# Scatters in two groups of four, a last query in two parts, and a first mask in two halves

## What was changed

The scatters of a sequence are issued as four (tiles 0 and 1) where all eight stood, and four (tiles 2 and 3) at the end of GpSimd's turn, behind the S_mid products; the wait for their landing moves from the end of a turn to just before the next overwriting of their source rows. The eviction of the last query (b = 7) is split into chunks 0 and 1 and chunks 2 to 7, and the first scores wait for the first part alone. States 4, 5 and 6, which stood between the query evictions, come behind them. The first mask of a sequence is applied in two halves, one PSUM bank each, and the first output matmuls wait for the first half alone.

```diff
 def scores(i, c):                                        # TensorE
-        pe.wait_ge(q_ready, i * 8 + 8)
+        pe.wait_ge(q_start_ready, i + 1)
 def outputs(i, c):
-    pe.wait_ge(a_ready, i * NC + c + 1)
+    if c == 0:
+        pe.wait_ge(a_half_ready, i + 1)
+    else:
+        pe.wait_ge(a_ready, i * NC + c + 1)
     if c >= 2:
+        pe.wait_ge(q_ready, i * 8 + 8)
...
     for h in range(2):
+        if c == 0 and h == 1:
+            pe.wait_ge(a_ready, i * NC + 1)
 def query(j, b):                                         # VectorE
+    for part in [slice(0, NC)] if b + 1 < PAIRS * R else [slice(0, 2), slice(2, NC)]:
...
+        if part == slice(0, 2):
+            ins.then_inc(q_start_ready, 1)
+    ins.then_inc(q_ready, 1)
 def queries_and_states(j, merging):
-        c = b + 2 if merging is not None else b
-        if 2 <= c < NC - 1:
-            state(j, c)
+        if 0 < b < 3:
+            state(j, b + 1)
+    for c in range(4, NC - 1):
+        state(j, c)
 def mask(i, c):
+    for heads in [slice(0, 1), slice(1, 2)] if c == 0 else [slice(0, 2)]:
...
+        if heads == slice(0, 1):
+            ins.then_inc(a_half_ready, 1)
+    ins.then_inc(a_ready, 1)
 def turn(i, routed, more):                               # GpSimd
     if more:
         norm_apply(i + 1)
     if routed:
+        if not at_start(i - 1):
+            scattered_all(i - 2)
         router_norm(i - 1)
...
     if routed:
-        scatter(i - 1)
+        ready_to_scatter(i - 1)
+        for t in range(2):
+            for n in range(2):
+                scatter(t, n)
     if more:
         residual(i, 2)
-with pool.Fori(1, S - 1) as i:
-    turn(i, True, True)
-    mids(i + 1, i)
-    scattered_all(i - 1)
+def turn_and_mids(i):
+    turn(i, True, True)
+    mids(i + 1, i)
+    for t in range(2, NT):
+        for n in range(2):
+            scatter(t, n)
+turn_and_mids(1)
+with pool.Fori(2, S - 1) as i:
+    turn_and_mids(i)
 turn(S - 1, True, False)
+for t in range(2, NT):
+    for n in range(2):
+        scatter(t, n)
```

More of the change, by code:

```diff
@@ L293, in build @@
         q_ready = sem("q_ready")
+        q_start_ready = sem("q_start_ready")
+        a_half_ready = sem("a_half_ready")
         kJ_psum = sem("kJ_psum")
@@ L1112, in query @@
                 dve.wait_ge(q_psum, j * 8 + b + 1)
[L1113 to L1116, removed]
+                for part in [slice(0, NC)] if b + 1 < PAIRS * R else [slice(0, 2), slice(2, NC)]:
+                    ins = v.scalar_tensor_tensor(
+                        out=qT[:, b // R, part, b % R, :],
+                        in0=four[b % 4].rearrange("p (n c) -> p n c", c=C)[:, part, :],
+                        scalar=0.0, in1=grow[:, b // R, :].rearrange("p (n c) -> p n c", c=C)[:, part, :],
+                        op0=ALU.max, op1=ALU.mult)
+                    if part == slice(0, 2):
+                        ins.then_inc(q_start_ready, 1)
+                ins.then_inc(q_ready, 1)
             def state(j, c):
@@ L1149, in mask @@
                 half = slice(c % 2 * R * C, (c % 2 + 1) * R * C)
[L1150 to L1153, removed]
+                for heads in [slice(0, 1), slice(1, 2)] if c == 0 else [slice(0, 2)]:
+                    n = heads.stop - heads.start
+                    ins = v.tensor_tensor(
+                        aT[:, c % 2, heads, :].rearrange("p h (r c) -> p h r c", c=C),
+                        pS[:, heads, half].rearrange("p h (r c) -> p h r c", c=C),
+                        wide(causal.unsqueeze(1).unsqueeze(1), P, n, R, C), ALU.mult)
+                    if heads == slice(0, 1):
+                        ins.then_inc(a_half_ready, 1)
+                ins.then_inc(a_ready, 1)
             def head_norm(i, c, last=False):
@@ L1528, in copy_rows, with ready_to_scatter @@
                 settle(pool)
-            def scatter(i):
+            def ready_to_scatter(i):
                 pool.wait_ge(tail_ready, i * 2 + 2)
@@ L1534, in scatter @@
                 settle(pool)
[L1535 to L1539, removed]
+            def scatter(t, k):
+                g.indirect_dma_start(out=xs_dram, in_=x1n[:, k, t, :], in_offset=None,
+                                     out_offset=bass.IndirectOffsetOnAxis(ap=rowi[:, k, t:t + 1], axis=0))\
+                    .then_inc(scattered, 16)
             def scatter_last(n, tiles):
```

## The program it belongs to

```python
x = x + layernorm(attn(layernorm(x)))      # 16 query heads, 4 key heads, D = 64
x = x + layernorm(ffn(layernorm(x)))       # 8 experts, top 2, F = 512

# attn, per head:  q = relu(x Wq), k = relu(x Wk), v = x Wv, g = log_sigmoid(x Wg1 Wg2 + b) / 16
S_t = exp(g_t)[:, None] * S_{t-1} + k_t (outer) v_t
o_t = (q_t * D ** -0.5) @ S_t               # then a norm per head, and Wo

# ffn:  logits = x router_w.T + router_b;  gates = softmax(top 2 of logits)
out += (silu(x gate_w[e]) * (x up_w[e])) @ down_w[e] * gate[e]     # rows that chose e
```

## The kernel as it stood

| | |
|---|---|
| median of 3 runs | 1340.28 us (1336.64 to 1340.6) |
| profiled execution | 1339.43 us, its span 1337.6 us |
| TensorE matmuls busy | 1195.0 us, 89% of the span |
| VectorE, ScalarE, GpSimd busy | 58%, 48%, 41% |
| chain that ended last | TensorE 72%, VectorE 11%, issue 9% |
| scores of a sequence, first to first (406.97 to 461.65 us) | 54.7 us |
| one query eviction on VectorE | 0.68 us |
| one state on VectorE (two instructions) | 0.46 us |
| one mask on VectorE | 0.68 us |
| one S_mid product on GpSimd | 0.62 us |
| TensorE's idle time at the state updates, 200 to 800 us | 38.3 us in 52 gaps |

### Profiler output for the unedited kernel

One profiled execution on the slowest core, in us unless ns is written; L12 is line 12 of the kernel. 1 busy time (PEld: TensorE's weight loads), 2 busy tenths in 40 slices (PEclk: granted clock), 3 DMA queues, 4 the chain that ended last, 5 costly groups with the idle time before them and its releaser, 6 DMA issues.

```text
span 1337.6 us, 29226 instructions
## 1 busy us (share of the span) xinstructions
PE 1195.0 (89%) x8910; PEld 962.3 (72%) x8910; DVE 771.7 (58%) x2380; ACT 641.0 (48%) x1653; POOL 551.7 (41%) x686
## 2 busy tenths in 40 slices
PE   7998988989889898898998988948999999999895
PEld 4876857658577585675766857737899998998872
DVE  5676766767667676676676766752333333333327
ACT  3753646437355374463643646323444444443336
POOL 2244354444544445435444454242333333333226
PEclk9998999999999999999999999968999999999998
DMA  6001010010100101101001010033311111111335
GB/s 258 9 25 33 8 39 16 24 32 12 35 19 21 32 18 30 32 8 35 18 26 32 8 32 16 21 135 102 111 47 49 47 48 47 47 47 47 107 139 207
DMA packets 59675, 67.49 MB, mean 50 GB/s; under 512 B 6896, under 2 KB 49664, under 8 KB 59264
## 3 DMA queue, kind: packets, MB, share of 16 engines
q1 hardware_dynamic: 48720, 41.10, 9.8%
q0 software_dynamic: 8448, 17.45, 4.0%
q10 hardware_dynamic: 2480, 8.61, 1.9%
HBM read 37.98 MB, written 29.15 MB: 50 GB/s over the span
## 4 chain that ended last, share of the span: by engine, by line
PE 72%; DVE 11%; issue 9%; ACT 4%; DMA 3%; POOL 1%; DVEq 0%; another core or an unknown queue 0%; POOLq 0%; ACTq 0%; SPq 0%
PE pO L761 9%; PE pO L594 8%; PE pO L599 6%; PE pW L627 5%; PE pA L578 5%; PE pA L752 4%; PE pA L753 4%; PE pA L552 4%; PE pJ L753 4%; PE pJ L752 4%; PE pT L610 3%; PE pO L563 3%; DVE qT L1113 2%; PE pJ L627 2%; PE pJ L512 2%
## 5 line engine op out<-in xcount | busy, mean ns | idle before, releaser
L1605 POOL DMA_INDIRECT expert_out<-y,tail x136 | 130.6, 960 | 263.8 <-ACT y L1020 236.6
L871 ACT ACTIVATE sq<-pO 128x512 f32<-128x512 f32 x128 | 75.9, 593 | 252.1 <-PE pO L594 203.9
L594 PE MATMUL pO<-vJ,aT 128*128 128x128 f32 x1024 | 140.8, 280 | 14.0 <-DVE aT L1150 14.0
L594 PEld LDWEIGHTS pO<-vJ,aT 128*128 128x128 f32 x1024 | 125.5, 191 | 35.0 <-issue 32.2
L1537 POOL DMA_INDIRECT expert_rows<-x1n,rowi x120 | 117.5, 979 | 63.5 <-issue 43.8
L761 PE MATMUL pO<-wdown_sb,vJ 128*128 128x128 f32 x1088 | 134.4, 277 | 0.0
L1157 DVE TENSOR_REDUCE ss<-sq 128x8 f32<-128x512 f32 x128 | 87.0, 679 | 78.1 <-ACT sq L871 76.5
L761 PEld LDWEIGHTS pO<-wdown_sb,vJ 128*128 128x128 f32 x1088 | 128.5, 194 | 0.0
L1405 DVE TENSOR_TENSOR vJ<-pA,kJ 128x256 f32<-128x256 f32 x136 | 57.5, 425 | 109.1 <-ACT kJ L1009 108.7
L599 PE MATMUL pO<-S_mid,qT 128*128 128x128 f32 x896 | 118.3, 275 | 0.0
L599 PEld LDWEIGHTS pO<-S_mid,qT 128*128 128x128 f32 x896 | 109.1, 192 | 0.0
(11 more groups left out here) (234 smaller groups left out, 2442.5 us busy)
## 6 DMA issues: line engine op xcount, KB each, us to landing
xt<-expert_rows SPq DMA_DIRECT2D x69, 130.0 KB
xa<-x SPq DMA_DIRECT2D x16, 256.0 KB, 2.7
xr<-x SPq DMA_DIRECT2D x16, 256.0 KB, 2.9
after_attention<-x SPq DMA_DIRECT2D x16, 256.0 KB
arena<-after_attention ACTq DMA_DIRECT2D x8, 512.0 KB
expert_rows<-zeros SPq DMA_DIRECT2D x8, 390.0 KB
expert_out<-y,tail POOLq DMA_INDIRECT x136
wgate_sb<-wgate SPq DMA_DIRECT2D x1, 2048.0 KB, 9.8
```

Of the source, the lines that this page charges most:

```text
L594: last = mm(o[:, g, h, :, :], aT[:, c % 2, h, g * P:(g + 1) * P], vJ[:, c, h, :], start=(h == 0 and g == 0), stop=(c == 0), skip_group_che ...
L1605: g.indirect_dma_start(out=ys_dram, in_=y[:, k, :], in_offset=None, out_offset=bass.IndirectOffsetOnAxis(ap=tail[:, k, 1:2].bitcast(U32), ...
```

## Expected

TensorE was taken to bound the attention stage, losing most per sequence at the state updates; 1340 - 81 (updates and queries) + 35 (waiting for normalised rows) = 1294 us, range 1266 to 1324.

## Measured

Run time went down by 4.2%.

| | before | after |
|---|---|---|
| median | 1339.22 us (1336.64 to 1340.6) | 1282.3 us (1281.28 to 1282.86) |
| ratio | | 0.9576, 95% interval 0.9559 to 0.9594 |
| profiled execution's span | 1337.6 us | 1280.7 us |
| TensorE matmuls busy | 1195.0 us | 1162.9 us |
| mean granted TensorE clock | 0.961 | 0.978 |

The median of before here has one run more than the one ahead of the prediction. A turn, the stretch from one sequence's first outputs to the next one's, is 3.92 us shorter; over 14 routed turns that is 55 us of the 57.

The account below looks back on a forecast made before the run.

Parts of the forecast that it names:

- the gain at the state matmuls: TensorE's state updates and the four query matmuls behind them: 5.1 + 1.3 = 6.4 us per routed turn given back.
- leftover gaps: At the state updates: 0.6 us per turn taken off the 6.4, leaving 5.8 us in 14 routed turns, 81 us.
- the chain: From query matmuls' end to normalised rows: last query 0.7, three states 0.5 each, last product 0.7, four scatters, about 8.5 us.
- the late four: Second four scatters, before GpSimd's next normalisation: rows at 11.6 us, TensorE waits 2.5 to 2.7 us, 35 us in 13 turns.
- what the three states do to the late four: Ahead of the state products: three states counted at 0.5 us each within the about 8.5 us before the normalised rows.
- the query and the mask cancel: Around the scores: split query saves about 0.4 us, halved mask 0.3, three states now precede that mask: about zero.
- The other side: At the state updates: four scatters keep them as gappy, only the 35 us waiting is new, 1376 us; slower 0.08.

## Review

### Why the prediction came out right, and where it was off

The forecast was 1294 us, 1266 to 1324; measured were 1282.3.

**The main cause.** In before, eight indirect DMAs in a row, 0.96 us each with 0.30 us between them, ran beside TensorE's 56 small state matmuls. The matmuls stopped and started for 6.06 us where 0.97 are enough, and the four query matmuls behind them ran at a granted clock of 0.60 and took 3.28 us instead of 1.98. The change lets four of the eight end before the state matmuls begin. After it they took 1.04 us and the queries 1.98 us, at a clock of 1.00. With this split alone the kernel took 1259.0 us, 80 us less; without it, all else of the change made, 1344.5 us. That the scatters and not the place in the program make the gaps is shown by moving all eight behind the state products: the state matmuls ran in one piece of 1.04 us, and a stall of 4.2 us stood in the next sequence's first chunks. That kernel also has the later wait for the scatters' landing and took 1350.1 us, so this wait is not what gained.

**Right, with some luck in the size: the gain at the state matmuls.** Forecast were 6.4 us a turn less 0.6 for leftover gaps, 81 us in 14 turns, and the split alone brought 80. So close a match is in part luck. No gap was left over, so the 0.6 us were taken off for something that did not come; the turn became 5.95 us shorter and not 6.4 (48.72 us, from 469.56 to 518.28, against 54.67), because 0.15 us went to a longer wait ahead of the scores (1.03 us, 0.88 in before) and some to places that were not looked for, and two of its turns ran some 1.3 us longer than the others.

**Right in the chain, sized too high: the late four.** The forecast was that the four scatters behind the state products (the late four) stand in front of GpSimd's normalisation and that TensorE waits 2.5 to 2.7 us a turn for the normalised rows, 35 us in 13 turns. In one turn of the kernel after the rows were there 11.24 us behind the end of the query matmuls (439.71 against 428.47) where 11.6 were forecast, and TensorE's transposes of them ran 2.3 us later than in before (11.37 us behind that end against 9.07). TensorE's two new waits, 0.75 us for the rows and 1.25 us before the transposes of the first chunk, make 2.0 us there. In the eleven turns from 200 to 800 us that normalise a next sequence they add up to 20.4 us, 1.9 a turn, which is 24 us over 13 turns instead of 35. The second wait was not foreseen, but it need not have cost anything of its own: the normalisation starts right behind the last scatter, so without it TensorE would have waited that much longer for the rows. No run takes this wait away alone.

**The step that failed: what the three states do to the late four.** The prediction put the loss on the late four's place behind the state products, and had the three states behind the queries in its chain with their own time alone, 1.5 of 8.5 us; beyond that it called the query, the mask and the states together about zero. By its own sum, without the three states TensorE would still have waited some 1 us a turn (11.6 less 1.5, against 9.1). It waited for nothing: with the split alone the late four start 0.03 us behind the end of the query matmuls (417.87 against 417.84), in the full change 3.27 us behind it (431.74 against 428.47). With the states between the queries the state products end ahead of the scores, so the last query and the last product leave the chain together with the states. Behind the queries, the states let the last S_mid products end only 2.6 us behind the start of the scores. With only the states put back between the queries, the change as a whole takes 1256.4 us instead of 1282.3. So the 57 us are a gain of 80 and a loss of some 26, with next to nothing from the rest; the loss is the states' order, and the split of the scatters costs none of it. That a burst beside the first chunks can also cost the pace of the matmuls behind it was shown where all eight stood there: 1.91 us for eight matmuls that otherwise take 1.06. Behind the late four of the change the clock stayed at 1.00 (436.6 to 440.0 us).

**Right: the query and the mask cancel, as far as it goes.** The wait ahead of the scores fell by 0.40 us and the one ahead of the first outputs rose by 0.31. Without the split of the scatters these parts, with the states behind the queries, made the kernel 0.4% slower; with the split, and the states put back, query and mask left no difference that can be told.

**The other side.** The strongest objection was that four scatters would keep the state matmuls as gappy as eight did. That did not happen; with six of them in the early place the gaps were 1.3 us and the kernel took 1290.6 us.

### What to carry to other kernels

A row of GpSimd's indirect DMAs is not free for an engine that shares no data with it: see what the critical engine does from a few microseconds into the row until one or two after it, and cut the row so that no dense run of small matmuls lies there. A gap put down to "issue" that is missing in the one turn that lacks some other engine's work points to that work, however low the DMA share; look in the program first whether the instruction behind the gap waits for another engine, as the transposes here did. When several parts are changed together, take each back alone: here one part gave 80 us and another, an order of instructions on VectorE, lost 26 of them, because GpSimd's work waits for it.

### What the runs showed of the hardware

Stalls without a data wait came with bursts of indirect DMAs at a DMA share of only 0.14 and 44 GB/s (446.3 to 452.4 us of before), so the bandwidth of the DMA engines as a whole is not what ran out. In the kernel with six early scatters other transfers took a share of 0.61 and 175 GB/s from 431 to 434 us, and TensorE ran through at a clock of 1.00. The Trainium skill's "DMA: Bandwidth & Descriptors" (SWDGE vs HWDGE vs iDMA) says that GpSimd computes such transfers' descriptors in software; the 0.96 us on GpSimd for each scatter of 128 rows agrees with that.

More than TensorE's own records are late in such a stall. In before, VectorE's statistics that follow the merge matmuls began at 449.32 us, though these are recorded as ended at 446.32; after the change the same instruction began right behind them. The two lines, before and after (start us, us, engine, line, operation, count, idle time before it; "remote" is a wait for which the profile finds no releasing instruction):

```profile
449.32 0.30 DVE L1176 BATCH_NORM_STATS2 st<-pW 128x6 f32<-128x128 f32 x1 [3.92 <-remote]
```

```profile
420.43 0.30 DVE L1195 BATCH_NORM_STATS2 st<-pW 128x6 f32<-128x128 f32 x1 [0.96 <-PE pW L635]
```

So in before either the matmuls' true ends or their signals came some 3 us late. In the kernel with all eight scatters late, VectorE's third mask waited 4.50 us in the same way, and the four late scatters of the change held a mask 1.29 us. What TensorE lacks in these microseconds, instructions, signals or a path to memory, no run here shows; with 20 small matmuls added ahead of the scatters the gaps still started after 23 state matmuls, and no more than that is settled.
